# Graph attention with layer norm: the values product of a group in two blocks of columns at two places of TensorE's order

### Which function is being tuned?

```python
feats   = jnp.einsum('bnf,hfo->bhno', h, kernel)
f_self  = jnp.einsum('bnf,hfd->hbnd', h, attention_kernel)
f_other = jnp.einsum('bnf,hfd->hbdn', h, attention_kernel_2)
scores  = jnp.einsum('hbnd,hbdm->hbnm', f_self, f_other)
masked  = a_h * scores
masked  = jnp.where(masked >= 0, masked, 0.2 * masked) / sqrt(16)
masked  = masked + jnp.where(a_h == 0, -1e9, 0.0)
attn    = softmax(masked, axis=-1) * (a_h != 0)
node    = relu(jnp.einsum('bhnm,bhmo->bhno', attn, feats) + bias)
out     = layernorm(x + node, axis=-1)
```

### What does the change do?

`ORDER` has two places for values instead of one: the first behind the second head's score and lift, the second behind the fourth head's score, where the only one was. At the first, `values` multiplies columns 0 to 255 of the four heads, at the second columns 256 to the stretch's width (256 or 220). Both wait for the same counts; only the second announces `pv_done`. `start`, which clears the bank's flags, is set in the first tile's first half alone. The group is still the one two back.

```diff
 VALUES_LAG = 2
+HW = W // 2
 LIFT_LAG = 3
...
-ORDER = (("s", 0), ("l", 0), ("s", 1), ("l", 1), ("s", 2), ("l", 2), ("s", 3), ("v", 0))
+ORDER = (("s", 0), ("l", 0), ("s", 1), ("l", 1), ("v", 0), ("s", 2), ("l", 2), ("s", 3), ("v", 1))
...
-            def values(g, b, par):
+            def values(g, b, par, half):
                 st, c = g // NT, g % NT
+                cols = slice(half * HW, HW if half == 0 else WIDTH[st])
                 pe.wait_ge(expd, at(b, VB, UNITS * (g + 1) + BUFS))
                 pe.wait_ge(pooled, at(b, GB, g + 1))
                 if c == 0:
                     pe.wait_ge(numer_free, at(b, NS, st + 1))
                 for h in range(H):
-                    m = nc.tensor.matmul(numer[h * OW:(h + 1) * OW, 0:WIDTH[st]], vals[par][:, c, h, :],
-                                         probs[:, g % PROBS, h, 0:WIDTH[st]], start=c == 0, stop=c == NT - 1,
+                    m = nc.tensor.matmul(numer[h * OW:(h + 1) * OW, cols], vals[par][:, c, h, :],
+                                         probs[:, g % PROBS, h, cols], start=c == 0 and half == 0, stop=c == NT - 1,
                                          skip_group_check=True)
-                m.then_inc(pv_done, 1)
+                if half == 1:
+                    m.then_inc(pv_done, 1)
...
                         elif g >= 0:
-                            values(g, b, par)
+                            values(g, b, par, i)
                         elif not first:
-                            values(GB + g, b - 1, 1 - par)
+                            values(GB + g, b - 1, 1 - par, i)
...
             for g in range(GB - VALUES_LAG, GB):
-                values(g, B - 1, 1)
+                for half in range(2):
+                    values(g, B - 1, 1, half)
```

### Where does the old version spend its time?

The page is one execution under the profiler, slowest core; times in us unless marked ns, Lnnn a source line. Parts: engine busy times, 40 slices in busy tenths (PEclk is TensorE's granted clock), DMA queues, the critical chain, the costliest instruction groups (busy, mean ns, idle before and its releaser), DMA issues.

```text
span 870.8 us, 14852 instructions
## 1 busy us (share of the span) xinstructions
PE 767.4 (88%) x4668; PEld 200.2 (23%) x4668; DVE 763.7 (88%) x1433; ACT 781.4 (90%) x1557; POOL 594.3 (68%) x591
## 2 busy tenths in 40 slices
PE   4298998999989999999999899899998999999993
PEld 3122222222222222222222222222222222222220
DVE  2288998899988999989998899889998899999993
ACT  1399999999999999999989999999998999899992
POOL 3066776586975867668776778758687586775763
PEclk9689999999999999999999999999999999999997
DMA  9892785637954579737877297554795377780300
GB/s 243 204 260 58 197 152 181 173 74 227 208 129 137 110 224 235 172 79 152 178 209 189 55 244 161 156 158 92 214 252 126 112 121 194 217 205 2 68 17 23
DMA packets 195717, 135.17 MB, mean 155 GB/s; under 512 B 177488, under 2 KB 177488, under 8 KB 195632
## 3 DMA queue, kind: packets, MB, share of 16 engines
q1 hardware_dynamic: 192800, 131.65, 60.5%
q10 hardware_dynamic: 2832, 2.49, 1.6%
HBM read 87.79 MB, written 9.36 MB: 112 GB/s over the span
## 4 chain that ended last, share of the span: by engine, by line
ACT 52%; DVE 19%; PE 17%; issue 8%; DMA 2%; ACTq 1%; POOL 0%; POOLq 0%; DVEq 0%
ACT probs L753 28%; DVE z L836 11%; ACT lows L746 10%; ACT probs L747 8%; PE numer L576 8%; PE z L538 6%; DVE probs L836 4%; ACT proj L685 2%; ACT o_sb L710 2%; PE misc L513 1%; ACT squares L702 1%; DMA w_val<-in_L_gnn_kernel 1%; DVE misc L875 1%; DVE yb L879 1%; PE misc L473 1%
## 5 line engine op out<-in xcount | busy, mean ns | idle before, releaser
L836 DVE SCALAR_TENSOR_TENSOR z<-z,maskT 128x512 f32<-128x512 f32 (+1 forms) x864 | 537.7, 673 | 0.0
L400 POOL TENSOR_TENSOR probs<-probs,lows 128x512 f32<-128x512 f32 (+1 forms) x288 | 359.8, 1249 | 239.8 <-ACT probs L747 231.1
L538 PE MATMUL z<-self_st,other_st 64*128 64x512 f16 (+1 forms) x2016 | 430.8, 379 | 67.9 <-ACT probs L753 46.7
L753 ACT ACTIVATE probs<-z 128x512 f32<-128x512 f32 (+1 forms) x864 | 463.6, 592 | 23.4 <-PE z L538 20.5
L576 PE MATMUL numer<-probs,vals 128*32 128x512 f32 (+1 forms) x2304 | 301.8, 596 | 4.2 <-ACT o_sb L710 4.2
L836 DVE SCALAR_TENSOR_TENSOR probs<-z,maskT 128x512 f32<-128x512 f32 (+1 forms) x288 | 191.5, 665 | 73.1 <-PE z L538 72.5
L538 PEld LDWEIGHTS z<-self_st,other_st 64*128 64x128 f16 x2016 | 110.4, 94 | 478.6 <-ACT probs L753 239.4
L746 ACT ACTIVATE lows<-z 128x512 f32<-128x512 f32 (+1 forms) x288 | 174.4, 606 | 31.6 <-DVE probs L836 30.5
L747 ACT ACTIVATE probs<-probs 128x512 f32<-128x512 f32 (+1 forms) x288 | 184.3, 640 | 0.0
L368 POOL TENSOR_SCALAR mask<-edges 128x1500 int16<-128x1500 f32 x96 | 138.6, 1444 | 16.0 <-DMA edges<-in_adj 8.3
L576 PEld LDWEIGHTS numer<-probs,vals 128*32 128x32 f32 x2304 | 46.0, 108 | 84.0 <-issue 56.6
(11 more groups left out here) (66 smaller groups left out, 235.8 us busy)
## 6 DMA issues: line engine op xcount, KB each, us to landing
edges<-in_adj SPq DMA_DIRECT2D x88, 750.0 KB, 6.0
parts_dram<-part SPq DMA_DIRECT2D x14, 384.0 KB, 4.1
self_st<-parts_dram SPq DMA_DIRECT2D x56, 96.0 KB, 3.4
other_st<-parts_dram SPq DMA_DIRECT2D x56, 96.0 KB, 4.1
edges<-in_adj SPq DMA_DIRECT2D x8, 468.8 KB
x_sb<-in_x SPq DMA_DIRECT2D x8, 352.0 KB
out<-cent SPq DMA_DIRECT2D x8, 352.0 KB
maskT<-mask SPq DMA_TRANSPOSE x96, 3.7
```

The lines of the kernel that those rows point to most:

```text
L400: pool.tensor_tensor(p, p, lows[:, g % 2, 0:WIDTH[st]], ALU.mult).then_inc(pooled, 1)
L538: return nc.tensor.matmul(z[:, v % BUFS, 0:WIDTH[st]], other_st[par][rows, h // RG, c * P:(c + 1) * P], self_st[par][rows, h // RG, st * W ...
L753: nc.scalar.activation(slot, bank, ACT.Exp, scale=LOW).then_inc(expd, 1)
L836: return nc.vector.scalar_tensor_tensor(out, z[:, v % BUFS, 0:WIDTH[st]], FLOOR, maskT[(par + st) % 2][:, c, 0:WIDTH[st]], ALU.max, ALU.mult)
```

### How fast was the old version?

| | |
|---|---|
| time, median of three runs | 873.48 us (873.09 to 873.86) |
| profiled execution | 872.52 us, span 870.8 us |
| PE (TensorE matmul) busy | 767.4 us, 88% |
| DVE (VectorE) busy | 763.7 us, 88% |
| ACT (ScalarE) busy | 781.4 us, 90% |
| POOL (GpSimd) busy | 594.3 us, 68% |
| granted TensorE clock, mean | 0.982 of full speed |
| chain that ended last, by engine | ACT 52%, DVE 19%, PE 17%, issue 8%, DMA 2% |

### What was expected?

The prediction took ACT, DVE and PE as all nearly full, PE's added work counting only in some stretches. It summed 873 + 16 - 10 + 2 to about 881 and predicted 880 us, between 860 and 900.

### Faster or slower?

The edit cost 1.8% of the run time.

The changed kernel takes 889.5 us (887.78 to 889.54), the kernel before 873.29 us in the same comparison: ratio 1.0182, 95% interval 1.0164 to 1.0199. That is 16.2 us slower.

The account below looks back on a forecast made before the run.

Parts of the forecast that it names:

- the second burst's cost: TensorE, all 288 groups: estimated 0.15 to 0.2 us a group, 43 to 58 us, a third reaching the end, 14 to 19 us.
- less idle of VectorE and ScalarE: Half a burst leaves the place where DVE waits for the next group's first score; 10 us given back.
- 2 us for GpSimd's product: The earlier first half needs GpSimd's product half a group sooner, which may cost 2 us where a mask is made.
- 0.09 us a burst: Part of a values burst on PE independent of columns, from 1.07 us for 512 and 1.00 for 476; a second burst repeats it.
- a second change from scores to values: On PE in each group, the scores' matmul starts 0.32 us before a burst against about 0.21 each: about 0.1 us more.
- a third of the sum: Share of PE's added 43 to 58 us expected to lengthen the run, since PE idles only some 8%: 14 to 19 us.
- seven scores in 1.50 us: Seven scores' matmuls in a row on PE, taken as about 0.21 us each to size the change from scores to values.
- 8% idle of the prediction: PE's idle share, PE being busy 92.07 of 100 us in the middle of the run.

### Why the prediction had the direction right and the size wrong

**Main cause of the measured 16.2 us:** TensorE, in order, waits at each stretch's first tile for ScalarE's copy of the sum bank `numer`, since the first half of that tile now comes half a group sooner and the copy doesn't. The wait grew from 4.2 to 30.2 us (23 times 1.3 us). With only the first tile of each stretch kept whole at its old place the changed kernel took 874.5 us instead of 889.5 (the kernel before: 872.9 beside it); with the copy two units sooner and TensorE's order as changed, 872.3 us (872.4 beside it). Two different edits with the wait in common take away 15 and 17 us. The original kernel with only that tile in halves, 24 groups of 288, took 882.7 us, 9.7 slower. What the sooner copy gives the kernel before was not tried, so that a part of the 17 may be its own; the 15 don't have this doubt.

**The missing term.** The prediction summed three terms: the second burst's cost, less idle of VectorE and ScalarE, and 2 us for GpSimd's product, the only thing that it had the earlier half wait for. It left out the third semaphore in `values`, `numer_free`, which is waited for only in a stretch's first tile. The diff showed it. Before the change PE already waited for the copy 23 times at 0.18 us: that small wait said that the burst stood right at the copy's end, with no slack for an earlier place. The forecast of 880 us held 7 us of loss, where 16 were measured. This is the step that failed.

**The direction was right by luck.** The forecast loss came from the second burst. With the wait taken away, in either way, the split and its two places cost nothing that could be measured: ratios to the kernel before 1.0010 (0.9993 to 1.0026) and 0.9992 (0.9976 to 1.0008). The measured loss is there only with a wait that the sum did not have.

**The second burst's cost, taken at 14 to 19 us, was wrong too.** I had fitted 0.09 us a burst that doesn't depend on columns (0.07 by the two durations without rounding the slope), charged it for the second burst, added 0.1 us for a second change from scores to values, and let a third of the sum reach the end. With the two halves one behind the other at the old place the kernel took 872.7 us, ratio 0.9995 (0.9986 to 1.0005), and a pair of halves lasted 1.01 us where one burst of 476 columns lasts 1.00. So the 0.09 us weren't there: a burst of 476 columns lasts 1.00 us but the next instruction starts 0.94 us behind its start, since its way through the array at the end overlaps what follows. What does cost is a change between scores and values: in the changed kernel a half of 256 columns takes 0.57 us from its start to the next matmul's, two of them 1.14, where 512 columns in one piece take 1.00 to the next. By the Trainium skill, "TensorEngine Tiling (Array Packing)", section "Key Properties", a change of the tiling mode drains the engine, while a change of tile within a mode does not; the trace agrees, with 0.14 us more where scores on 64 rows stand between the halves on 128 rows and 32 columns, and about nothing where they don't. Over 288 groups 0.14 us are an estimated 40 us of TensorE, close to the 43 to 58 forecast; what was wrong was that a third of it would land on the end. That hardly any did is shown by the 874.5 us with eleven tiles of twelve split.

**The scores were mis-sized as well.** I took seven scores in 1.50 us as 0.21 us each. But the trace of the kernel before also has six in 0.82 us, 0.14 each, and waits of the weight loads within the seven:

```profile
431.99 0.09 PEld L538 LDWEIGHTS z<-self_st,other_st 64*128 64x128 f16 x1 [0.45 <-DVE z L836]
...
472.16 0.82 PE L538 MATMUL z<-self_st,other_st 64*128 64x512 f16 x6
```

Scores on the two halves of the rows run side by side: in the changed kernel two together last 0.39 us, as one alone does in the kernel before. The 1.50 us hold waits for VectorE and ScalarE that the busy time doesn't show. So PE had more room than "92% busy" said, and the extra changes between scores and values could vanish in it; that they did so there is argued, not shown. (The 8% idle of the prediction were those of the middle; over the span it was 12%.)

**Of the 10 us given back some 6 were there, net, and the falls spent them.** The prediction took a third of ScalarE's 30.5 us of waits for VectorE, but one of 14.3 us among them lay at the start. With the first tile whole these waits fell to 24.4 us, while ScalarE's waits for lifts rose from 20.5 to 38.5. In that kernel batches without a fall of the clock took 101.7 to 101.8 us against 102.4 to 102.8 before, some 0.8 us a batch, or 6 us over eight. Five falls in mid-run in the profiled execution, one of them twice as long, bring the time back to the kernel before's, and the fastest of its ten executions, 868.7 us, had the highest mean clock, 0.977 against 0.964 to 0.973. With the copy two units sooner most batches took 102.2 to 102.3 us, only some 0.3 less than before. The gain doesn't come from the earlier place as such: the whole burst there took 896.3 us.

**The clock was not in the prediction.** The changed kernel has five falls to the lower level in mid-run, 1.3 us each by batches with and without one. With small transposes in the rests at each batch's end they were gone in the profiled execution and the time was 885.2 us, 4.3 less (3.7 by the ratios to the kernel before in each comparison), the extra work included. So of the changed kernel's time some 4 to 6 us are the falls. How they hang together with the wait is open: five stayed when the wait was removed by keeping the first tile whole, one when the copy came sooner, and with the wait alone, 24 groups split, there was one. The kernel before isn't free of a lower clock either: its mean granted clock was 0.982 in the profiled execution and 0.966 to 0.983 in 32 others, which took 871.5 to 875.5 us (one at 0.972 took 871.46). Where in those runs it was lower is not on record, so what share of the 16.2 us the falls are stays open too. By the Trainium skill, "TensorE: Matmul & The Clock Gate", "Part 1: The HAM clock gate", the array runs at either 1.2 or 2.4 GHz according to how busy it has been; the trace agrees on the two levels, with a granted clock of 0.50 between 352 and 355 us behind a rest of 0.97 us at the batch's end, but rests of 0.97 and 0.99 us at two other batches' ends, and of 0.90 us at the same place of the kernel before, were followed by no fall.

**GpSimd's 2 us were right in size for the changed kernel,** where PE waited 1.6 us for its product; it waited 5.5 us with the first tile whole and 6.4 with the copy two units sooner.

**What stays open.** The parts don't add up. The wait alone costs a batch 1.06 us in the kernel before (103.57 against 102.51), but taking it out of the changed kernel saves 2.1 us a batch without a fall (103.85 against 101.75) by keeping the first tile whole and 1.6 (against some 102.25) by the sooner copy. The wait hurts more where the values are split everywhere; why was not tried.

### What carries over to other kernels?

When a piece of work moves up in an in-order engine's program, list every semaphore it waits for, those of the first round as well, and find for each the instruction that satisfies it and what the mover's old place had in common with it: here the old place was tied to the copy by the unit it waited for, and the new one was not. A wait of 0.2 us that comes at every boundary is a warning that there is no slack. Price a split by a run of back-to-back pieces, not by the constant of a fit.

### What did the runs show of the hardware?

- Two blocks of 256 and 220 columns, one behind the other, last 1.01 us where one of 476 lasts 1.00; with scores between the halves, two halves of 256 columns take about 0.14 us more than one burst of 512 (1.14 against 1.00 us from start to next start).
- Rests of TensorE of 0.90 to 0.99 us at a batch's end went with falls of the clock in five batches and not in two, at 1.3 us a fall; with eight transposes, about 1.5 us of TensorE's time in and beside each rest, the profiled execution had none in mid-run and its batches took 104.0 us, where the changed kernel's with a fall took 105.1.
- A lower mean granted clock isn't always paid for: the kernel before took 871.46 us at 0.972 and 871.54 at 0.983; where in the run the first had the lower clock is not on record.
